# Ternary weight rows rounded to bf16 by GpSimd's DMA queue in an eight-core audio tower

## The chip, the cores and the metric

The kernel runs on all eight cores of one Trainium2 chip. Each core takes eight of the 64 sequences, cut into ten patches each, so 80 rows of 512 numbers, and every core needs all weights. The metric is the device time in microseconds of the slowest core. Engines are named as in the profile: PE is TensorE, PEld its weight load, DVE is VectorE, ACT is ScalarE, POOL is GpSimd, SP is SyncE. A small q behind a name (ACTq, SPq) is that engine's sequencer issuing a DMA.

## The reference

What is computed, cut to what matters (the four attentions and the mixture of experts are ordinary ones and only named):

```
h = patches @ tok_W.T + tok_b
h = h + attention_L0a(layernorm(h))
h = h + block_L0f(layernorm(h))            # attention, then 8 experts of 352
h = h + attention_L1(layernorm(h))
h = h + relu(layernorm(h) @ Q5(w_fc).T)**2 @ Q5(w_proj).T          # L1 MLP, 2048 wide
h = h + attention_L2(layernorm(h))
h = h + rms(silu(g) * u) @ T(w_proj).T     # L2 MLP, 2048 wide;  g, u = layernorm(h) @ T(w_gate_up).T
h = h + attention_L3(layernorm(h))
h = h + scaled MLP L3(layernorm(h))        # 1408 wide
```

Q5 and T quantise a weight in groups of 64 along its rows. Q5 tries 16 scales for each group and keeps the one of least squared error ("int5"). T is ternary: the scale is the mean magnitude of the group, and each weight becomes its sign times the scale, or zero when its magnitude is at most half the scale; the kernel takes the weight itself, rounded to bf16, off that result, and adds it again in the transposing matmul.

## The kernel before

Two lists of steps are written into one program. `steps` is the network itself, stage by stage. `quant` is the quantisation of the weights of the L1 and L2 MLPs, which depends on no activation and is spread beneath the stages ahead. Each engine executes its parts of both lists strictly in the order written; `ORDER` holds, for "pe", "act" and "dve", a list of runs that alternate between the two: so many slices of `steps`, so many of `quant`, and so on. POOL executes all of `quant` and then all of `steps`.

A job is a tile of 128 x 2048 weights. Jobs 0 to 7 are int5. The twelve ternary jobs, called T0 to T11 here, are four of the L2 down projection (T0 to T3) and eight of gate and up (T4 to T11, chunks 0, 4, 1, 5, 2, 6, 3, 7). They begin when the int5 ones end, one every three units of `ternary_units` (L1912 and on). Up of chunk c of the L2 MLP needs T(4+2c) and T(5+2c).

The path of one ternary job before the change:

- The natural weights (f32, 1 MB) are loaded into one of two `w_nat` buffers by a DMA that ACT issues at the end of `Narrow` of the job two ahead (`start_load`, L1366 and on).
- `Narrow` (ACT, L1748 and L1750) writes the magnitude `mag` and then a bf16 copy `w`, both 128 x 2048, from the f32 buffer, then issues the next load. It waits for the set of four bf16 rows (`w`, `mag`, `sign`, `more`; there are four sets) to be free, which is when the job four earlier has been stored to DRAM.
- `Magnitude` (DVE, L1763) takes the sign bits of `w`; it waits for `Narrow`.
- `FoldMagnitude` (PE, L1787; DVE, L1796 to L1801) sums magnitudes by group and makes scale and half scale; its PE part waits for `Magnitude`.
- `Half` 0 (DVE, L1821, L1822) and `Half` 1 (DVE, L1824, L1825) make the quantised rows less the weights.
- `TurnWeights` parts 0 to 3 (PE, L1704, L1705: eight matmuls of 128 columns each; ACT, L1710: a copy) transpose into `sign`. There is one bank for it, so a part waits until ACT has copied the last. T0 to T7 are then stored to DRAM (L1713) and loaded again by SP as slabs; T8 to T11 stay in SBUF.

Other steps that the prediction names: `Up` (L1133), `HidTurn` (L1214, L1224) and `Down` (L1264) are the MLPs; `Values` (L748 and L759 to L769) makes the values of an attention, and in L2, where heads are padded from 16 to 32 columns, POOL clears the pad of `vbuf` (L748). `SplitX` and the split after `HidTurn` (L376 to L382) cut an activation into three bf16 parts for the L2 MLP. `NormRows` and `NormTurn` (L450 to L554) are the layer norms. The scales of L3 are loaded into `w_nat` buffers by SP once the last `Narrow` has read them.

Of the kernel before, what the change touches and what calls it, by code (L numbers as in the profile page):

```python
# [27 lines left out]
SEQS, SEQ, D = 64, 10, 512  # L28
# [8 lines left out]
INT5_JOBS = 8  # L37
QMAX = 15.0
# [19 lines left out]
    ],  # L58
    "dve": [
# [86 lines left out]
def build(nc, ins, out):  # L146
    with ExitStack() as ctx:
# [83 lines left out]
        nat_in = [signal(f"nat_in{i}") for i in range(3)]  # L231
        stored = {n: [signal(f"stored_{n}_{i}") for i in range(4)] for n in stores}
# [91 lines left out]
        class Step:  # L324
# [3 lines left out]
            def pool(self, e): pass  # L328
# [402 lines left out]
        class Values(Step):  # L731
# [12 lines left out]
            def pool(self, e):  # L744
# [931 lines left out]
        class TurnWeights(Step):  # L1676
# [4 lines left out]
            def __init__(self, job, part):  # L1681
# [8 lines left out]
                elif part == 3:  # L1690
                    self.stored = job.stored = job.set.free = stored[job.matrix][job.number % 4].mark(16)
# [539 lines left out]
```

## Time and profile before

| | us |
|---|---|
| median of 3 runs | 815.06 |
| the runs | 814.0, 815.06, 826.17 |
| profiled execution, own time | 813.27 |
| its span, slowest core (core 0) | 811.5 |
| spans of the eight cores | 807.7 to 811.5 |

All durations below are from the profiled execution, core 0. The difference between its own time and its span, 1.8 us, lies around the instructions. Busy columns count time in which an engine executed something; a wait is not counted. In the chain of waits each line is a piece of the chain that ended last, with start, length and the instruction. The f32 matmuls are counted twice there (two passes each), so "x2" is one matmul of the code.

### The profile page before, as it was taken

The numbers are of one execution on the slowest core, as the hardware profiler recorded it, in microseconds if no ns is written. First come the engines' busy times: TensorE is split into PE (matmuls) and PEld (weight loads), VectorE is DVE, ScalarE is ACT, GpSimd is POOL, SyncE is SP. The second block draws the span as 40 slices with busy tenths as digits, with TensorE's granted clock in tenths as the row PEclk, the third lists the DMA queues.
The fourth block names the chain that finished last, engine by engine and source line by source line (L and its number), as shares of the span: only waits on it lengthen the run. The fifth ranks groups of instructions, "written<-read, shape, count | busy, mean of one in ns | idle before, by whom it ended". The sixth has DMA issues, their size and how long they took to land.

```text
span 811.5 us, 9191 instructions; the slowest of 8 cores (807.7 to 811.5 us)
## 1 busy us (share of the span) xinstructions
PE 665.4 (82%) x3283; PEld 317.6 (39%) x3283; DVE 681.5 (84%) x924; ACT 607.5 (75%) x632; POOL 18.7 (2%) x37
## 2 busy tenths in 40 slices
PE   4997997985775689899999989666997587977688
PEld 1333442421231334344444434223456555644343
DVE  4699999999999999899979989989768978965242
ACT  4999889898989989998998998894675466510110
POOL 4400000000000000000000000000000000000000
PEclk9999999998999999999999999997999698997699
DMA  7942032450140024146446425105879255588120
GB/s 209 309 160 97 1 133 75 146 165 0 61 140 1 0 54 139 55 150 209 149 147 211 132 96 214 48 0 189 281 201 278 98 181 192 169 274 261 40 78 9
DMA packets 41469, 108.58 MB, mean 134 GB/s; under 512 B 12064, under 2 KB 21072, under 8 KB 35792
## 3 DMA queue, kind: packets, MB, share of 16 engines
q1 hardware_dynamic: 16560, 77.58, 29.2%
q10 hardware_dynamic: 24864, 30.41, 12.0%
q8 instruction: 27, 0.44, 0.2%
q14 instruction: 18, 0.15, 0.1%
HBM read 96.28 MB, written 11.70 MB: 133 GB/s over the span
## 4 chain that ended last, share of the span: by engine, by line
PE 40%; DVE 37%; ACT 13%; issue 8%; DMA 1%; ACTq 0%; DVEq 0%
DVE errs L1589 15%; ACT w_err L1570 7%; PE bank L1133 7%; PE half L1545 6%; PE half L1552 6%; PE bank L1264 5%; PE bank L596 4%; ACT w_int L1507 3%; PE half L1133 2%; DVE compact L816 2%; PE bank L991 2%; DVE masked L812 1%; PE half L1542 1%; DVE w_int L1632 1%; PE half L1704 1%
## 5 line engine op out<-in xcount | busy, mean ns | idle before, releaser
L1589 DVE TENSOR_REDUCE errs<-w_err 128x32 f32<-128x2048 f32 x128 | 287.4, 2278 | 22.5 <-ACT w_err L1570 21.9
L1570 ACT ACTIVATE w_err<-half 128x1024 f32<-128x1024 f32 x256 | 252.8, 1057 | 32.4 <-PE half L1552 21.5
L1507 ACT ACTIVATE w_int<-w_ratio 128x2048 uint8<-128x2048 f32 x120 | 233.9, 1950 | 3.3 <-DVE w_ratio L1465 3.3
L1545 PE MATMUL half<-w_int,w_err 128*128 128x512 fp8e4 x480 | 147.8, 390 | 53.7 <-ACT w_err L1570 53.4
L1552 PE MATMUL half<-w_int,w_err 128*128 128x512 fp8e4 x512 | 157.1, 389 | 3.3 <-DVE w_int L1516 3.3
L1545 PEld LDWEIGHTS half<-w_int,w_err 128*128 128x128 bf16 x480 | 36.1, 99 | 150.2 <-ACT w_err L1570 123.2
L1552 PEld LDWEIGHTS half<-w_int,w_err 128*128 128x128 bf16 x512 | 50.7, 99 | 73.0 <-issue 14.3
L1133 PE MATMUL bank<-slab,xT 128*80 128x352 f32 (+1 forms) x176 | 62.5, 490 | 1.6 <-ACT xT L554 1.0
L596 PE MATMUL bank<-slab,xT 128*80 128x512 f32 (+4 forms) x128 | 51.3, 530 | 4.6 <-DVE rows L660 3.8
L991 PE MATMUL bank<-slab,oT 128*80 128x512 f32 x88 | 44.1, 628 | 2.7 <-ACT oT L926 2.7
L1264 PE MATMUL bank<-slab,hidT 128*80 128x512 f32 (+1 forms) x86 | 40.6, 593 | 0.0
L1542 PE MATMUL half<-w_ratio,c_ident 128*128 128x512 f32 x64 | 34.8, 670 | 4.3 <-ACT w_nat L1663 3.1
L1133 PEld LDWEIGHTS bank<-slab,xT 128*80 128x80 f32 x176 | 26.2, 154 | 26.1 <-issue 7.3
L596 PEld LDWEIGHTS bank<-slab,xT 128*80 128x80 f32 x128 | 19.2, 160 | 23.8 <-issue 17.6
L1704 PE MATMUL half<-ident,w_err 128*128 128x128 bf16 x144 | 22.0, 232 | 6.4 <-ACT w_err L1710 3.0
L1710 ACT CAST w_err<-half 128x512 bf16<-128x512 f32 x24 | 14.0, 585 | 14.7 <-PE half L1705 13.7
L991 PEld LDWEIGHTS bank<-slab,oT 128*80 128x80 f32 x88 | 13.1, 158 | 22.0 <-issue 14.7
L1704 PEld LDWEIGHTS half<-ident,w_err 128*128 128x128 bf16 x144 | 14.9, 105 | 15.9 <-issue 13.4
L1542 PEld LDWEIGHTS half<-w_ratio,c_ident 128*128 128x128 f32 x64 | 12.3, 210 | 19.9 <-issue 9.1
L919 PE MATMUL bank<-fullT,vbuf 80*64 80x80 f32 (+2 forms) x224 | 19.4, 265 | 0.6 <-ACT oT L926 0.6
L1465 DVE TENSOR_TENSOR w_ratio<-w_ratio,gstat 128x2048 f32<-128x2048 f32 x8 | 18.3, 2286 | 0.7 <-ACT w_ratio L1453 0.7
L554 ACT COPY xT<-bank 128x320 f32<-128x320 f32 x9 | 3.9, 430 | 20.1 <-PE bank L545 20.1
(276 smaller groups left out, 951.7 us busy)
## 6 DMA issues: line engine op xcount, KB each, us to landing
w_nat<-in_n_L_gu ACTq DMA_DIRECT2D x8, 1024.0 KB, 6.6
slab<-in_moe_d SPq DMA_DIRECT2D x8, 768.0 KB, 4.5
slab<-in_moe_g SPq DMA_DIRECT2D x8, 704.0 KB, 4.0
slab<-in_moe_u SPq DMA_DIRECT2D x8, 704.0 KB, 4.0
slab<-in_L0a_wq SPq DMA_DIRECT2D x4, 1024.0 KB, 15.1
slab<-in_L0a_wo SPq DMA_DIRECT2D x4, 1024.0 KB, 5.4
slab<-in_L0f_wq SPq DMA_DIRECT2D x4, 1024.0 KB, 4.7
slab<-in_L0f_wo SPq DMA_DIRECT2D x4, 1024.0 KB, 5.6
```

The costliest lines, as they stand in the source:

```text
L596: i = e.matmul(self.bank[0:T, c:c + n], src[0:kn, k, :], w[0:kn, k, :], start=(k == 0), stop=(k == len(kw) - 1))
L919: i = e.matmul(mix_bank.ap[p:p + dp, c * T:(c + 1) * T], vbuf[:, v * dp:(v + 1) * dp], self.turn.g[:, j, :], start=True, stop=True)
L991: i = e.matmul(self.bank[0:T, :], oT[:, self.at + c, :], self.slab.by_depth(D)[:, c, :], start=(self.at + c == 0), stop=(self.last and c = ...
L1133: i = e.matmul(o, x[:, k, :], rhs, start=(k == 0 and x is xs[0]), stop=(k == KC - 1 and x is xs[-1]))
L1264: i = e.matmul(acc_bank.ap[0:T, :], x[0:n, j, :], w[0:n, j, :], start=(self.first and j == 0 and x is xs[0]), stop=(self.last and j == len ...
L1507: e.activation(c.r, c.job.v, ACT.Relu, bias=QMAX, scale=-1.0 / c.n).then_inc(q_placed.sem, 1)
L1542: e.matmul(bank, ident[:, :], c.job.v[:, part], start=True, stop=False)
L1545: e.matmul(bank, take, c.before.r[:, part].bitcast(F8), start=False, stop=True, skip_group_check=True)
L1552: i = e.matmul(bank, add, c.r[:, part].bitcast(F8), start=False, stop=True, skip_group_check=c.k > 0)
L1570: e.activation(c.d[:, half * HALF:(half + 1) * HALF], halves[half][:, :], ACT.Square, bias=-c.lacks * c.n).then_inc(q_sq.sem, 1)
L1589: e.tensor_reduce(c.job.errs[:, c.k, :], by_group(c.d), AX, ALU.add).then_inc(q_read.sem, 1)
L1704: e.matmul(self.bank.ap[:, c:c + P], w[:, c:c + P], ident16[:, :], start=True, stop=False)
```

## The change

T2 to T11 no longer pass through `w_nat`. A new step `NarrowLoad`, executed by POOL, issues a DMA from the f32 weights in DRAM into the bf16 rows `w` of the set itself; the DMA rounds. T0 and T1 keep the old path (`NATURAL` is 10, eight int5 jobs and two). For the ten others `Narrow` is the magnitude alone, now read from bf16, and ACT issues no load. `Magnitude` waits for the arrival instead of `Narrow`, and PE's part of `FoldMagnitude` for `Narrow` instead of `Magnitude`.

A set's `free` is now the end of the transposing matmuls of the job that had it (`turned`), and the new `sign_free`, the landing of its store, is waited for by `Magnitude` alone, on DVE. The loads of T2 and T3 are issued after `Magnitude` of T1 in the list, which on POOL means as soon as the last int5 candidates have let go of the buffers; the load of T(j+4) is issued when Tj is transposed, five units ahead of its `Narrow`. The pad of `vbuf` in L2 is cleared by DVE, in the late part of `Values`. SP's load of the L3 scales waits for `Narrow` of T0 and T1. `ORDER` is written anew for all three engines.

```
+NATURAL = INT5_JOBS + 2
 ORDER = {
...
-            def pool(self, e):
+            def late_dve(self, e):
                 if self.pad:
                     e.wait_ge(*self.done)
...
-                at = n % 3 if n < INT5_JOBS + 2 else (INT5_JOBS + n % 2) % 3
...
+                at, self.half_in = n % 3, None
+                if n < NATURAL:
+                    self.buf = nat_bufs[at]
...
+                    arriving = nat_in[at]
+                else:
+                    arriving = set_in[n % 4]
+                self.in_sem, self.arrived = arriving.sem, arriving.mark(16)
...
+        class NarrowLoad(Step):
...
+            def pool(self, e):
+                job = self.job
+                for f in job.set_free:
+                    e.wait_ge(*f)
+                w = job.set.w
+                e.dma_start(w.rearrange("p (c i) -> p c i", i=D) if job.up else w, job.load).then_inc(job.in_sem, 16)
...
-                    self.stored = job.stored = job.set.free = stored[job.matrix][job.number % 4].mark(16)
+                    self.stored = job.stored = job.set.sign_free = stored[job.matrix][job.number % 4].mark(16)
+                    job.set.free = self.turned
...
             def act(self, e):
-                e.wait_ge(*self.job.arrived)
-                for f in self.free:
-                    e.wait_ge(*f)
-                e.activation(self.job.set.mag, self.job.w, ACT.Abs)
-                yield
-                e.copy(self.job.set.w, self.job.w).then_inc(t_narrow.sem, 1)
-
-                if self.next_job:
-                    self.next_job.start_load(e)
+                job = self.job
+                e.wait_ge(*job.arrived)
+                if job.number < NATURAL:
+                    for f in job.set_free:
+                        e.wait_ge(*f)
+                    e.activation(job.set.mag, job.w, ACT.Abs)
+                    yield
+                    e.copy(job.set.w, job.w).then_inc(t_narrow.sem, 1)
+                else:
+                    e.activation(job.set.mag, job.set.w, ACT.Abs).then_inc(t_narrow.sem, 1)
...
-                e.wait_ge(*self.job.narrow)
+                e.wait_ge(*(self.job.narrow if self.job.number < NATURAL else self.job.arrived))
+                if self.job.sign_free:
+                    e.wait_ge(*self.job.sign_free)
...
-                e.wait_ge(*self.job.split)
+                e.wait_ge(*self.job.narrow)
...
+                    elif at == 1 and j < 2:
+                        quant.append(Magnitude(jobs[INT5_JOBS + j]))
+                        if j == 1:
+                            for k in (2, 3):
+                                quant.append(NarrowLoad(Job(*todo[k])))
...
+                        if at == 7 and j + 4 < len(todo):
+                            quant.append(NarrowLoad(Job(*todo[j + 4])))
```

What the new `ORDER` does, read by laying its runs over the two lists. In the int5 part a few sums and candidates of jobs 2 and 7 stand some steps later or earlier. In the ternary part the quantisation stands further ahead of the network:

| stretch of `steps` | in it before | in it after |
|---|---|---|
| L1 MLP, up to its last Down (PE) | Fold T0 to T3, Turn T0 part 0 to T2 part 1 | Fold T0 to T4, Turn T0 part 0 to T2 part 3 |
| L1 MLP's sum to SplitX (DVE) | Half 1 of T3 to both of T7 (9 halves), 5 Magnitude, 5 Fold | both halves of T5 to T9 (10), 5 Magnitude, 6 Fold |
| first Up of the L2 MLP to its end (PE) | Turn T7 part 2 to T11 part 3 (18 parts), Fold T9 to T11 | Turn T10 part 0 to T11 part 3 (8 parts) |

In the L1 MLP, DVE now does both halves of T4 and Magnitude of T5 ahead of the sum that ends the MLP. In the L2 MLP the last part of T11 stands in Up of chunk 2, where before it stood in Up of chunk 3; and Down of chunk 1 stands behind Up of chunk 3, as before.

## Rows read from the trace of the kernel before

**Rows 1.** The page: busy time by engine.

```profile
PE 665.4 (82%) x3283; PEld 317.6 (39%) x3283; DVE 681.5 (84%) x924; ACT 607.5 (75%) x632; POOL 18.7 (2%) x37
```

**Rows 2.** Windows: length, busy PE, PEld, DVE, ACT, POOL, granted clock, DMA share, GB/s.

```profile
0.00:572.50 572.50, 470.22 (x1995) 202.59 (x1995) 522.92 (x596) 514.07 (x497) 18.47 (x36) 0.97 0.36 118
572.50:610.20 37.70, 37.58 (x224) 17.83 (x224) 25.46 (x41) 25.24 (x29) 0.00 (x0) 1.00 0.79 250
610.20:675.50 65.30, 45.05 (x467) 35.51 (x468) 57.37 (x130) 37.06 (x52) 0.20 (x1) 0.83 0.56 175
675.50:725.80 50.30, 46.92 (x352) 29.34 (x352) 41.13 (x68) 22.11 (x31) 0.00 (x0) 0.95 0.69 218
725.80:811.50 85.70, 65.62 (x246) 32.38 (x246) 34.66 (x92) 8.96 (x26) 0.00 (x0) 0.81 0.33 107
```

**Rows 3.** Timeline of ACT (start, length): one Narrow and its load's issue.

```profile
651.46 1.91 ACT L1748 ACTIVATE w_err<-w_nat 128x2048 bf16<-128x2048 f32 x1
653.27 1.89 ACT L1750 CAST w_err<-w_nat 128x2048 bf16<-128x2048 f32 x1
655.19 0.37 ACTq L1377 DMA_DIRECT2D w_nat<-in_n_L_gu  x1
```

**Rows 4.** Waits of DVE, 572.5 to 725.8 us: total, times, longest.

```profile
DVE gstat L1796 <- PE half L1787: 5.4, 4, 1.8
DVE w_err L1763 <- ACT w_err L1750: 3.2, 1, 3.2
...
DVE w_ratio L1763 <- ACT w_err L1750: 2.4, 2, 2.0
```

**Rows 5.** Timeline of PE in the L1 MLP: one Fold, one Turn part.

```profile
574.51 1.07 PE L1787 MATMUL half<-w_int,ident 128*128 128x128 bf16 x16
575.41 4.47 PE L1133 MATMUL bank<-slab,xT 128*80 128x512 f32 x10
...
582.62 0.22 PE L1704 MATMUL half<-ident,w_int 128*128 128x128 bf16 x1
...
583.07 1.04 PE L1133 MATMUL bank<-slab,xT 128*80 128x512 f32 x2
```

**Rows 6.** Chain of waits in the L1 MLP: a HidTurn, four slices of Down.

```profile
600.04 0.28 PE half L1214 x4
...
606.70 3.46 PE bank L1264 x8
```

**Rows 7.** Timeline of DVE: Magnitude, Fold's part, Half 0, Magnitude.

```profile
655.26 0.69 DVE L1763 TENSOR_SCALAR w_ratio<-w_err 128x2048 uint16<-128x2048 uint16 x1 [0.41 <-ACT w_err L1750]
...
660.10 0.29 DVE L1796 TENSOR_REDUCE gstat<-half 128x32 f32<-128x128 f32 x1 [1.75 <-PE half L1787]
...
660.73 1.23 DVE L1821 TENSOR_TENSOR w_ratio<-w_err,gstat 128x2048 bf16<-128x2048 bf16 x1
661.99 1.23 DVE L1822 TENSOR_TENSOR w_ratio<-w_ratio,gstat 128x2048 bf16<-128x2048 bf16 x1
664.87 0.69 DVE L1763 TENSOR_SCALAR w_int<-w_int 128x2048 uint16<-128x2048 uint16 x1 [1.65 <-ACT w_int L1750]
```

**Rows 8.** POOL's one instruction behind its first 30 us.

```profile
618.40 0.20 POOL L748 MEMSET vbuf<- 80x128 f32 x1 [588.36 <-PE bank L759]
```

**Rows 9.** Chain of waits in the L2 MLP: start, length, piece.

```profile
695.21 1.16 DVE row_out L1188
...
706.17 1.24 DVE w_ratio L1825
...
713.60 2.80 PE half L1133 x12
...
720.29 5.36 PE bank L1264 x24
```

**Rows 10.** The tile w_nat, 560 to 725 us (1 MB from ACT's queue).

```profile
DMA to landing us min/median/max: 4.3/6.8/10.0
```

**Rows 11.** The line L1713: the stores of T0 to T7.

```profile
DMA to landing us min/median/max: 2.6/4.9/10.0
```

More of the change, by code:

```diff
@@ L231, in build @@
         nat_in = [signal(f"nat_in{i}") for i in range(3)]
+        set_in = [signal(f"set_in{i}") for i in range(4)]
         stored = {n: [signal(f"stored_{n}_{i}") for i in range(4)] for n in stores}
@@ L1378, in start_load, with take_set @@
                             ).then_inc(self.in_sem, 16)
+            def take_set(self):
+                self.set = sets.next()
+                self.sign_free = self.set.sign_free
+                self.set_free = [self.set.free] if self.set.free else [b.free for b in self.set.holders if b.free]
             def store_view(self, ap):
@@ L1667, in late_act, with __init__ @@
                     e.dma_start(self.job.store, self.job.store_view(self.job.w)).then_inc(self.stored[0], 16)
+        class NarrowLoad(Step):
+            def __init__(self, job):
+                self.job = job
+                job.take_set()
+            def pool(self, e):
[4 more added lines that the diff above has]
+                e.dma_start(w.rearrange("p (c i) -> p c i", i=D) if job.up else w, job.load).then_inc(job.in_sem, 16)
         class JobLoad(Step):
@@ L1720, in __init__ @@
             def __init__(self, aps, holders):
-                self.holders, self.free = holders, None
+                self.holders, self.free, self.sign_free = holders, None, None
                 self.w, self.mag, self.sign, self.more = [
@@ L1735, in build @@
         class Narrow(Step):
-            next_job = None
             def __init__(self, job):
-                job.set = sets.next()
                 self.job = job
-                self.free = [job.set.free] if job.set.free else [b.free for b in job.set.holders if b.free]
-                job.narrow = job.buf.free = t_narrow.mark()
-            def act(self, e):
-                e.wait_ge(*self.job.arrived)
-                for f in self.free:
-                    e.wait_ge(*f)
-                e.activation(self.job.set.mag, self.job.w, ACT.Abs)
-                yield
-                e.copy(self.job.set.w, self.job.w).then_inc(t_narrow.sem, 1)
-                if self.next_job:
-                    self.next_job.start_load(e)
+                if job.number < NATURAL:
+                    job.take_set()
+                job.narrow = t_narrow.mark()
+                if job.number < NATURAL:
+                    job.buf.free = job.narrow
+            def act(self, e):
+                job = self.job
+                e.wait_ge(*job.arrived)
+                if job.number < NATURAL:
+                    for f in job.set_free:
[5 more added lines that the diff above has]
+                    e.activation(job.set.mag, job.set.w, ACT.Abs).then_inc(t_narrow.sem, 1)
         class Magnitude(Step):
@@ L1925, in ternary_units @@
                     if at == 0:
-                        narrow = Narrow(jobs[INT5_JOBS + j])
-                        quant.append(narrow)
-                        if j + 2 < len(todo):
-                            narrow.next_job = Job(*todo[j + 2])
+                        quant.append(Narrow(jobs[INT5_JOBS + j]))
+                    elif at == 1 and j < 2:
[3 more added lines that the diff above has]
+                                quant.append(NarrowLoad(Job(*todo[k])))
                     elif at == 1:
@@ L2049, in build @@
         l3_loaded = Vectors(pairs=[(s, ins[n_]) for s, n_ in zip(l3_scales, ("l3_gate_s", "l3_up_s"))],
-                            after=[job.narrow for job in jobs[-2:]] + [jobs[INT5_JOBS - 1].slab.read])
+                            after=[job.narrow for job in jobs[INT5_JOBS:NATURAL]] + [jobs[INT5_JOBS - 1].slab.read])
         n = Norm(h[:, :], D, xT, written, "ln_rms", vec, 1e-24 / D, late=3)
```

7 lines of the change are left out of this document (2 added, 5 removed), and 24 rows, old and new, of the table ORDER.

## The prediction

> **What bounds the kernel now.** I read the page first, then a table of windows by stage, then waits, timelines and the chain inside the stages that the change touches. The page shows PE, DVE and ACT busy for 75 to 84% of the span, POOL for 2% [rows 1]; shares over the whole span say little, as the table shows. Up to 572.5 us DVE is busy for 523 of 572 us: the int5 search, which the change leaves alone. Behind 725.8 us no quantisation is left, and nothing changes. What is in play are 153.3 us in three stages, each with another limit [rows 2]:
>
> - L1 MLP, 37.7 us: PE is busy for 37.58 of them. Every matmul of the quantisation in this stage lengthens it.
> - L2 attention, 65.3 us: DVE is busy for 57.4, PE for 45.1 at a granted clock of 0.83, ACT for 37.1. DVE limits.
> - L2 MLP, 50.3 us: PE 46.9, DVE 41.1, ACT 22.1. The chain shows that PE isn't the real limit: from 695.2 to 707.4 us it runs on DVE, and 3.8 us more go between the end of Up at 716.4 and Down at 720.3 [rows 9].
>
> ACT limits none of them by its sum (84.4 of 153.3 us). It does by order: DVE waited 3.2 + 2.4 us for the second half of `Narrow` and 1.65 more at 664.87 [rows 4, 7], and 5.4 us for the Fold's matmuls, which stand behind Magnitude and so behind the same copy. So removed ACT time isn't worth its sum; it is worth those waits, and a quantisation that runs further ahead.
>
> **What is taken from ACT.** The copy costs 1.92 us from start to start of what follows (653.27 to 655.19), the issue of the load 0.37 us [rows 3]. Ten of each: 22.9 us of ACT's 84. Abs stays, ten times; the trace has it from f32 only, at 1.91 us for 2048 columns. From bf16 it could cost between 0.69 us, as the 16-bit Magnitude of the same tile does on DVE [rows 7], and 1.91; I take 1.91, the same engine's row. With ACT off the path the difference is nothing.
>
> **L1 MLP (PE bound).** A Fold costs PE 0.90 us (574.51 to 575.41), a Turn part 0.45 (582.62 to 583.07) [rows 5]. One Fold and two parts more before the last Down: 0.90 + 2 x 0.45 = 1.8 us. Then DVE: behind the Fold of T4 six slices of Down remain, 0.86 us each (four in 3.46 [rows 6]), 5.2 us. Meanwhile DVE does the Fold's part (0.63), Half 0 and 1 of T4 (4.9) and Magnitude of T5 (0.65), 6.2 us by the spacing of [rows 7]; the sum that ends the MLP comes 1.0 us late. Stage: +2.8 us.
>
> **L2 attention (DVE bound).** One half and one Fold's part more: 2.5 + 0.6 = 3.1 us [rows 7]. The pad: POOL's memset took 0.20 us [rows 8], so +0.2 on DVE, and with it a wait for the four matmuls of Values, behind which Heads is queued on DVE: 0 if those are done, 1.1 us if DVE arrives with Values just begun (it is four small matmuls); I take 0.3. Against this go the waits for the copy in this stage: 0.41 + 1.65 in front of Magnitude and 1.75 in front of the Fold's reduction [rows 7], 3.8 us. Sum -0.2. PE has ten Turn parts in the last piece of the attention where it had six or seven, each with an ACT copy before the next, so I round to +0.2.
>
> **L2 MLP.** Taken out of PE: ten Turn parts and three Folds, 10 x 0.45 + 3 x 0.90 = 7.2 us; from DVE five or six halves, which were the 12 us piece of the chain. What then remains on PE: 96 matmuls of Up and 48 of Down at 0.22 (24 in 5.36 [rows 9]), 31.4 us; four HidTurn 1.1 (0.28 each [rows 6]); eight Turn parts 3.6. The last part of T11 comes in Up of chunk 2, so Up of chunk 3 waits for nothing, and Down of chunk 1 (2.6 us) fills the hole that stood ahead of 720.29. I add 1.5 for Turn T11 part 0, which stands a fixed 6.5 us behind the first Up while DVE has gate work (1.16 [rows 9] and a shorter pass) and two halves (4.9) there, 0.5 in front of the last Down, and 2 for small gaps: 40.1 us against 50.3. Stage: -10.2.
>
> **What is hidden.** POOL's ten issues stand beside nothing: POOL has 0.2 us of work behind its start [rows 8]. Its queue holds only NarrowLoads in order, each behind the transposition of the set's last job, which comes in that order anyway. The wait on `sign_free` is in DVE's queue, ahead of all of DVE; stores landed in 2.6 to 10.0 us [rows 11] and Magnitude of T(j+4) is six units or some 15 us behind the store's issue: nothing, unless a store takes 15. The landing of the loads is what the trace doesn't show. Nearest rows: 4.3 to 10.0 us, median 6.8, for the same megabyte from ACT's queue [rows 10]; half the bytes are written, so below could be 4. The tightest place is T5: its load starts when T1 is transposed, and from there PE has five parts, two Folds, four slices of Down and a HidTurn (7.8 us), then DVE 3.1 us before Magnitude of T5 is due: 11 us. Elsewhere four jobs of about 11.5 us share a cycle of which processing takes some 27 us, so a landing up to 19 us is covered. I take 7 to 9 us: covered. Int5 sums moved by a few steps: 0, within 1 us either way.
>
> **Sum.** +2.8 + 0.2 - 10.2 = -7.2 us on the profiled execution's own 813.27, so 806.1. The median of the runs lies 1.8 us above that execution, so I forecast 807.9 us.
>
> **Rivals.**
> - *The attention gives too.* On its chain the copy also delays main-stream ACT work; if two copies and issues there (2 x 2.3) count beyond the DVE waits, and the L1 MLP's late sum (1.0) doesn't appear: 5.6 us more, 802 us. For it: ACT's parts are strictly in order. Against: DVE is 88% busy there and gets more work.
> - *The gain is taken back.* DVE's 3.3 us more in the attention are paid in full, and the L2 MLP gives only PE's 7.2: +2.8 + 3.3 - 7.2 = -1.1, so 814 us. For it: DVE's share. Against: the waits of [rows 4] have one cause.
> - *Loads come late (slower).* POOL's queue lands a rounding megabyte slower than ACT's: this decides from 11 us at T5 and from 19 us everywhere. At 21 us T5 costs 10 us, because DVE is held ahead of the L1 MLP's sum; the later cycles 2 us each, two of them, and the stall isn't won back by the L2 MLP: +14 on the forecast, 822 us. One way to get there: POOL might be held up by DVE while it prepares a DMA. DVE works without gaps for long here, and in the new order one block in the attention is five halves, three Magnitudes and two Folds' parts: 5 x 2.5 + 3 x 0.65 + 2 x 0.63 = 15.7 us; held for all of it, a load lands in 7 + 15.7 = 23 us, past both points. Held for one Magnitude (0.69) it isn't late at all. For it: the profile has no such DMA. Against: three times the median of the same bytes is needed. The Trainium skill (SBUF — State Buffer, section Who interferes with whom) states a rule against this change: GpSimd's descriptor generation is starved while a DVE instruction runs in a mode that takes the port pair they share, and a tensor_tensor has no such mode. By that rule the candidate is Magnitude, and the time is the forecast's; no run here shows it yet, and so the longer hold keeps its chance.
> - *It doesn't do what it says:* the values rounded by DMA reach the same buffers, and the waits are on arrival; I see no way in which ACT's copy could remain. No chance of its own.
>
> **Chances.** Forecast 0.50 (804 to 812), attention gives too 0.17, taken back 0.20, late 0.13. The range reaches from 799 to 821: most of the first rival and the nearer half of the late one. By more than 2% (16.3 us, about what a measurement of this kernel can tell from no change) faster, below 798.8: only the far end of the first rival, 0.06. Slower, above 831.4: landings of some 30 us, 0.03. Within: 0.91.
>
> **What would show it.** ACT's L1750 group falls from 12 to 2, its busy time by 19 us; a queue of POOL's with 10 MB read and 5 written; waits of Magnitude for ACT gone; L1 MLP about 40.5 us, attention 65.5, L2 MLP 40. Wrong would make it: Magnitude or Abs waiting for a DMA (late loads), an attention of 68 us or more (taken back), an L2 MLP above 45 us, or DVE instructions longer than 1.22 us where POOL's queue works.

## The result: slower by 0.6%, and what the profile after shows

| | before | changed |
|---|---|---|
| median of 10 runs, us | 815.54 | 821.42 |
| lowest, highest | 814.0, 858.86 | 813.68, 824.15 |
| ratio to before (95% interval) | | 1.0057 (1.0032 to 1.0081) |
| the profiled execution | 813.27 | 823.89 |

The kernel is unchanged within 2%, but the interval excludes 1: it is slower, where the forecast was 807.9 us with a range of 799 to 821. Every median here and below is over all executions of a kernel, but a ratio compares only those in which no die is over 1% longer than the other at a lower clock and the time is within 1.5% of the kernel's fastest, so the two can point in opposite ways.

The page of the profile after is that of core 3. Its busy line and DMA queues answer to [rows 1]:

```profile
PE 687.0 (84%) x3283; PEld 329.1 (40%) x3283; DVE 682.3 (83%) x925; ACT 592.2 (72%) x622; POOL 25.6 (3%) x46
...
q1 hardware_dynamic: 16560, 77.58, 29.6%
q10 hardware_dynamic: 20352, 19.92, 8.5%
q0 software_dynamic: 4512, 5.24, 5.1%
```

ACT lost ten instructions, DVE gained the pad, and q0 is POOL's new queue (its MB are the bf16 bytes written). PE of core 3 is busy for 21.6 us more with the same 3283 instructions than PE of core 0 was before. The view of the cores says where:

```profile
core 0: 809.0 us, clock 0.933
core 1: 808.6 us, clock 0.940
core 2: 818.7 us, clock 0.914
core 3: 821.9 us, clock 0.908
core 4: 810.6 us, clock 0.940
...
core 7: 810.0 us, clock 0.945
```

Six cores end at 808.6 to 810.6 us, where before's slowest ended at 811.5. Cores 2 and 3 end 8 to 13 us later, at a lower clock. The metric is the slowest of eight cores, so the stages are read on core 0 and the clock apart from them. Windows of core 0, cut at the first and behind the last matmul of each of the two MLPs, answer to [rows 2]:

```profile
0.00:567.20 567.20, 471.78 (x1995) 202.48 (x1995) 522.81 (x596) 512.06 (x496) 19.66 (x38) 0.96 0.37 115
567.20:613.60 46.40, 41.81 (x264) 20.93 (x264) 33.37 (x52) 22.84 (x28) 2.24 (x3) 0.96 0.83 206
613.60:681.50 67.90, 53.48 (x558) 41.99 (x556) 61.39 (x137) 36.02 (x57) 3.74 (x5) 0.81 0.75 169
681.50:719.90 38.40, 37.38 (x227) 21.68 (x225) 29.14 (x51) 8.90 (x16) 0.00 (x0) 0.97 0.60 170
719.90:809.00 89.10, 68.41 (x246) 32.15 (x246) 34.69 (x92) 8.96 (x26) 0.00 (x0) 0.80 0.36 118
```

From here on a stage runs from one copy of xT on ACT to the next, a mark that every core and kernel has. A core has "full clock" if its mean granted clock over the run is above 0.928.

| us | before, core 0 (all cores) | changed, core 0 (full clock) |
|---|---|---|
| L1 MLP starts | 572.1 (569.5 to 573.3) | 566.7 (565.9 to 570.3) |
| L1 MLP | 41.3 (41.1 to 42.7) | 50.7 (49.6 to 54.8) |
| L2 attention | 59.7 (59.6 to 59.9) | 60.6 (60.4 to 64.1) |
| L2 MLP | 55.9 (55.9) | 45.1 (45.1 to 46.2) |

The L2 MLP gave 10.8 us and the int5 part 5.4, and the L1 MLP took 9.4. Behind the last copy of this table core 0 takes 85.9 us where it took 82.5: from 777 us to its end the granted clock of cores 0 and 1 is 0.81, and that of core 0 was 0.98 in its last 28.5 us before. The other full-clock cores take 80.9 to 81.6 us there (80.0 to 82.5 before). In the window of the L1 MLP PE stands idle for 4.6 of 46.4 us, where it had 0.1 of 37.7. The chain of waits of core 0 names two causes, both DMAs:

```profile
554.63 5.22 DMA L_fc_store<-w_nat
559.87 15.97 DMA w_nat<-in_n_L_dn
...
577.68 1.75 ACT w_err L1779
579.47 0.59 ACT row_tmp L1150
580.09 0.69 DVE row_out L1179
...
601.38 10.05 DMA L_dn_store<-w_err
611.55 0.69 DVE w_err L1793
612.24 1.15 DVE w_int L1854
613.45 1.11 issue
614.55 0.75 DVE h L1297
```

Its waits price the first one:

```profile
DVE row_out L1179 <- ACT row_tmp L1150: 9.7, 2, 7.8
...
ACT w_err L1777 <- DMA w_nat<-in_n_L_dn: 4.3, 1, 4.3
```

T1's own load, still in f32 from ACT's queue, takes 16 us where this megabyte took 7 [rows 10]. ACT's Narrow of T1 waits for it, and the MLP's own `row_tmp` is queued behind Narrow. The second is `sign_free`: Magnitude of T5 waits for the store of T1, and the sum h stands behind it on DVE. The DMA view of 553 to 600 us has what runs beside these:

```profile
slab<-L_pr_store SPq DMA_DIRECT2D x4, 1024.0 KB, 16.2
...
w_err<-in_n_L_dn POOLq DMA_DIRECT2D x2, 512.0 KB, 14.2
w_nat<-in_n_L_dn ACTq DMA_DIRECT2D x1, 1024.0 KB, 16.0
```

SP's four slab loads landed in 6.4 us in the same stretch before, in 16.2 now: POOL's two loads of T2 and T3, issued at 555, share the engines with them. The stores of `L_dn` are hit most: that of T1 lands in 10.0 to 13.5 us on the full-clock cores, where it took 7.0 to 12.9 on the eight cores before. Line 1739, the stores, on cores 0 and 4 of the changed kernel, answers to [rows 11]:

```profile
DMA to landing us min/median/max: 4.4/7.3/13.7
...
DMA to landing us min/median/max: 4.6/6.3/16.3
```

That POOL is held up by DVE is not what happened. In 626 to 648 us of core 0 DVE is busy for 20.94 of 22 us. The loads issued there took POOL their usual time and landed in 10.2 and 8.7 us (timeline, then DMA view):

```profile
628.80 0.78 POOL L1692 DMA_DIRECT2D w_int<-in_n_L_gu  x1 [7.46 <-PE half L1731]
638.38 0.74 POOL L1692 DMA_DIRECT2D w_err<-in_n_L_gu  x1 [8.80 <-PE half L1731]
```

```profile
w_int<-in_n_L_gu POOLq DMA_DIRECT2D x1, 512.0 KB, 10.2
w_err<-in_n_L_gu POOLq DMA_DIRECT2D x1, 512.0 KB, 8.7
```

The Trainium skill (SBUF — State Buffer, section Who interferes with whom) lets only a DVE instruction that takes the shared port pair starve descriptor generation. The trace agrees: Halves of 1.22 us, which are tensor_tensor, held neither of these two issues, and DVE's own durations stayed as before (errors 2.28 us, Halves 1.22, Magnitude 0.69).

### The profile page after: what moved, and what is told of

Its sections match the earlier page's. It is cut to its first block, busy times and chain, and to the rows that moved or that the text cites. A ratio compares the mean times of both kernels' runs of the same rounds, so it can differ in the third digit from the quotient of the medians.

```text
span 821.9 us, 9178 instructions; the slowest of 8 cores (808.6 to 821.9 us)
## 1 busy us (share of the span) xinstructions
PE 687.0 (84%) x3283; PEld 329.1 (40%) x3283; DVE 682.3 (83%) x925; ACT 592.2 (72%) x622; POOL 25.6 (3%) x46
## 4 chain that ended last, share of the span: by engine, by line
PE 50%; DVE 21%; ACT 13%; issue 8%; DMA 7%; ACTq 0%; POOL 0%; DVEq 0%; POOLq 0%
PE half L1556 9%; PE half L1563 9%; ACT w_err L1581 7%; PE bank L1136 7%; DVE errs L1600 6%; PE bank L599 6%; PE bank L1267 4%; PE bank L994 3%; ACT w_int L1518 2%; PE half L1553 2%; DMA w_nat<-in_n_L_dn 2%; PE half L1136 2%; PE bank L762 1%; DMA L_dn_store<-w_err 1%; DMA w_nat<-in_n_L_pr 1%
## 5 line engine op out<-in xcount | busy, mean ns | idle before, releaser
L1556 PE MATMUL half<-w_int,w_err 128*128 128x512 fp8e4 x480 | 154.4, 405 | 50.2 <-ACT w_err L1581 49.9
L1563 PE MATMUL half<-w_int,w_err 128*128 128x512 fp8e4 x512 | 163.8, 404 | 4.7 <-DVE w_int L1527 4.7
L1556 PEld LDWEIGHTS half<-w_int,w_err 128*128 128x128 bf16 x480 | 40.0, 101 | 145.6 <-ACT w_err L1581 103.9
L1563 PEld LDWEIGHTS half<-w_int,w_err 128*128 128x128 bf16 x512 | 52.4, 103 | 80.3 <-issue 35.4
L599 PE MATMUL bank<-slab,xT 128*80 128x512 f32 (+4 forms) x128 | 56.4, 575 | 0.8 <-ACT xT L557 0.8
L994 PE MATMUL bank<-slab,oT 128*80 128x512 f32 x88 | 46.4, 655 | 2.2 <-ACT oT L929 2.2
L1267 PE MATMUL bank<-slab,hidT 128*80 128x512 f32 (+1 forms) x86 | 42.5, 610 | 0.0
L1136 PEld LDWEIGHTS bank<-slab,xT 128*80 128x80 f32 x176 | 27.0, 156 | 28.3 <-issue 9.8
L599 PEld LDWEIGHTS bank<-slab,xT 128*80 128x80 f32 x128 | 20.9, 172 | 22.6 <-issue 17.4
L1730 PEld LDWEIGHTS half<-ident,w_err 128*128 128x128 bf16 x144 | 15.3, 108 | 17.9 <-issue 11.7
L548 PE MATMUL bank<-c_ident,normed_row 80*128 80x80 f32 x36 | 4.8, 259 | 17.4 <-DVE normed_row L497 6.8
```

The costliest lines, as they stand in the source:

```text
L599: i = e.matmul(self.bank[0:T, c:c + n], src[0:kn, k, :], w[0:kn, k, :], start=(k == 0), stop=(k == len(kw) - 1))
L994: i = e.matmul(self.bank[0:T, :], oT[:, self.at + c, :], self.slab.by_depth(D)[:, c, :], start=(self.at + c == 0), stop=(self.last and c = ...
L1136: i = e.matmul(o, x[:, k, :], rhs, start=(k == 0 and x is xs[0]), stop=(k == KC - 1 and x is xs[-1]))
L1267: i = e.matmul(acc_bank.ap[0:T, :], x[0:n, j, :], w[0:n, j, :], start=(self.first and j == 0 and x is xs[0]), stop=(self.last and j == len ...
L1556: e.matmul(bank, take, c.before.r[:, part].bitcast(F8), start=False, stop=True, skip_group_check=True)
L1563: i = e.matmul(bank, add, c.r[:, part].bitcast(F8), start=False, stop=True, skip_group_check=c.k > 0)
```

## The experiments

Fifteen kernels, each timed in 5 rounds beside the kernel before, in four groups on four chips (a group's kernels share one chip, so they are compared within it). Besides the median I count, over each kernel's runs within 2% of its fastest, the core runs with a mean granted clock of 0.928 or less ("low clock"), and take mean and spread (standard deviation) of the spans of the others. A core run is one core in one execution. Those of one execution are not independent, since the low clock mostly comes to both cores of a pair, so where it matters the executions are counted too. The first row is the measurement of the result above, whose chip is not on record.

| kernel (group) | median us | ratio, 95% interval | full clock: mean, spread | low clock |
|---|---|---|---|---|
| changed kernel | 821.4 | 1.0057 (1.0032 to 1.0081) | 809.5, 4.1 | 22 of 80 |
| loads_wait (1) | 815.2 | 0.9985 (0.9972 to 0.9998) | 805.6, 4.6 | 8 of 104 |
| sign_late (1) | 823.0 | 1.0065 (1.0038 to 1.0093) | 807.5, 2.8 | 36 of 96 |
| old_order (1) | 818.8 | 1.0024 (1.0009 to 1.0038) | 812.3, 2.6 | 2 of 96 |
| loads_on_act (1) | 840.3 | 1.0302 (1.0282 to 1.0323) | 830.9, 1.7 | 15 of 40 |
| both_waits (2) | 820.7 | 0.9923 (0.988 to 0.9965) | 802.4, 1.8 | 26 of 80 |
| both_head_old (2) | 809.2 | 0.9926 (0.9904 to 0.9948) | 805.1, 2.0 | 0 of 72 |
| both_tail_old (2) | 824.2 | 1.0107 (1.0085 to 1.013) | 807.7, 1.8 | 14 of 32 |
| store_rule (2) | 827.9 | 1.0138 (1.0113 to 1.0163) | 814.4, 4.7 | 26 of 48 |
| head_old (3) | 819.7 | 1.003 (1.0005 to 1.0055) | 808.7, 5.0 | 0 of 88 |
| head_sign (3) | 815.0 | 0.9975 (0.9948 to 1.0002) | 807.3, 3.0 | 0 of 80 |
| both_int5_old (3) | 815.4 | 0.9991 (0.9968 to 1.0015) | 808.5, 3.2 | 0 of 88 |
| before_head_new (3) | 818.0 | 1.0012 (0.9981 to 1.0042) | 812.0, 1.7 | 10 of 88 |
| both_last_old (4) | 815.6 | 0.9943 (0.9913 to 0.9972) | 807.0, 3.0 | 8 of 80 |
| both_early_old (4) | 816.3 | 0.9962 (0.9914 to 1.001) | 804.6, 3.3 | 10 of 56 |
| both_late_head (4) | 810.8 | 0.9896 (0.9861 to 0.9931) | 805.1, 2.2 | 0 of 40 |

The kernel before has 1 of 208, 0 of 136, 8 of 256 and 2 of 112 in the four groups (the 8 are two executions in which a whole die had it), with medians of 815.9, 816.3, 815.7 and 818.4 us, means of 811.2, 810.8, 810.9 and 811.4 us, and spreads of 2.0, 1.9, 2.2 and 3.2.

### Group 1: the two late DMAs, the order, the loads

**loads_wait.** POOL waits for T1's load ahead of those of T2 and T3.

```diff
                 for f in job.set_free:
                     e.wait_ge(*f)
+                if job.number < NATURAL + 2:
+                    e.wait_ge(*jobs[NATURAL - 1].arrived)
                 w = job.set.w
```

> One edit: POOL's loads of T2 and T3 wait until T1's own load has landed (in the changed kernel they start 5 us before it and T1 takes 16 us for what took 7 before). Theory A, collision of loads: T1 lands in 7 to 10 us, the L1 MLP of core 0 (from one copy of xT to the next, 50.7 us in the changed kernel, 41.3 before) shrinks by 4 to 6 us to about 45 to 47, and the cores with full clock end at 803 to 806 instead of 809 to 810. Theory B, the order puts too much quantisation into the L1 MLP, whatever the loads do: stays at 50 to 51 us. Theory C, the wait of Magnitude for the store of the set's last job holds DVE: this edit leaves it, so at most a part is won and h of the L1 MLP still comes right behind a store's landing.

The full-clock mean of 805.6 is theory A's. The median is 6.2 us under the changed kernel's, and not by that alone: three of 13 executions have a core at low clock, where eight of ten had. The L1 MLP is not as A had it: 45.5 us on core 1, 50.6 on core 0, 57.9 on core 5. The chains of core 1 and, below the gap, core 5 show what remained:

```profile
597.08 10.22 DMA L_dn_store<-w_err
607.42 0.69 DVE w_err L1795
608.12 1.15 DVE w_int L1856
609.32 1.11 issue
610.43 0.75 DVE h L1297
...
598.68 22.55 DMA L_dn_store<-w_err
621.35 0.69 DVE w_err L1795
622.05 1.14 DVE w_int L1856
623.25 1.11 issue
624.36 0.75 DVE h L1297
```

Read the two columns of numbers: the same store of T1 lands in 10 us on one core and in 22.6 on another, and h follows it at a fixed 3.1 us. That is theory C on top of A.

**sign_late.** Magnitude of T4 to T11 becomes empty, and Half 1 does its work.

```diff
                 else:
+                    if self.job.sign_free:
+                        e.wait_ge(*self.job.sign_free)
+                        step(e.tensor_scalar(s.sign.bitcast(U16), s.w.bitcast(U16), 0x8000, None, ALU.bitwise_and))
                     step(e.tensor_tensor(s.more.bitcast(U16), s.more.bitcast(U16), s.sign.bitcast(U16), ALU.bitwise_or))
```

> One edit: Magnitude of T4 to T11 moves into Half 1 of the same job, where its result is first needed, and with it the wait for the store (same work on DVE, 0.69 us each, a few slices later). Theory C: the L1 MLP gets shorter by what the wait cost, 0.2 us on core 0 and about 4 us on cores whose store of T1 lands after 11 us; 49 to 50.5 us on core 0. Theory A (collision of loads) and B (order): within 0.5 us of 50.7 on core 0. A stall of DVE at Half 1 for the store would speak against moving it.

In the profiled execution only cores 6 and 7 have full clock, with L1 MLPs of 49.6 and 46.9 us (51.6 and 54.8 in the changed kernel): 2 and 8 us less. Theory C explains 1.5 and 3.6 of that, the waits for the store on these cores of the changed kernel; the rest it does not explain, and these are two cores of one execution. Core 0 (52.4) is at low clock and says nothing. The spread falls to 2.8, the mean by 2.0. The median doesn't fall: 36 of 96 core runs are at low clock, in 11 of 12 executions, which no edit here had aimed at. Its order is that of loads_wait, on the same chip, with three of 13: the waits have a part in the clock too, and which part was not tested.

**old_order.** The lists in ORDER give the sequence of the kernel before; nothing else is changed.

> The changed kernel's loads, buffers and waits, with the order of before on PE, ACT and DVE (Narrow of T2 to T11 is one piece where it was two). Theory A: T2 and T3 are still loaded beside T1's load and the slabs, so the L1 MLP still loses some 4 us or more against 41.3. Theory B: the L1 MLP is back at 41 to 42.5 us. Both: the L2 MLP keeps most of its 56 us (at most 4 us less, since ACT's copies are gone), and the last int5 job ends as late as before (564.6 us for its dequantisation on core 0, 561.7 in the changed kernel) if that gain came from the order.

L1 MLP 41.0 to 42.9 us, starting at 569.5 to 573.9: theory B's numbers, so with the old order the late DMAs do no harm there. A said they would anyway, and was wrong in that: they cost only where the order puts their waits ahead of main-stream work. The L2 MLP is at 56.7 to 60.9 us on full-clock cores, without the gain of 4 us that I had allowed for, and the whole is slower than before.

**loads_on_act.** NarrowLoad goes, Narrow copies and starts a load again.

```diff
+                e.activation(job.set.mag, job.w, ACT.Abs)
+                yield
+                e.copy(job.set.w, job.w).then_inc(t_narrow.sem, 1)
+                if self.next_job:
+                    self.next_job.start_load(e)
-                    e.activation(job.set.mag, job.set.w, ACT.Abs).then_inc(t_narrow.sem, 1)
```

> The changed kernel's order, free rule and waits, with all loads in f32 from ACT's queue and ACT's copy to bf16 back behind each Abs (T2's load starts when T0 is narrowed, as before). Theory A: no POOL load beside T1's, T1 lands in about 7 us, and the L1 MLP is 43 to 46 us. Theory B: 50 us or more, since ACT has four more copies in it. Both: the attention grows by 2 to 4 us against the changed kernel's 60.6 (copies on ACT ahead of main-stream work), and the L2 MLP stays within 2 us of 45.1. If cores lose clock in the first 180 us here as often as in the changed kernel, POOL's DMAs have no part in it.

Both theories missed: L1 MLP 63.8 and attention 73.9 us on core 0. Its longest wait on DVE there is the one that the change had removed:

```profile
DVE w_err L1791 <- ACT w_err L1777: 8.4, 2, 7.0
```

The new order is worth its gain only with the copies off ACT. The L2 MLP has it (45.5 us) because by then the quantisation is over. This run has no load from POOL and still 15 of 40 core runs at low clock (four of them by a hair, at 0.926 to 0.928), and its profile has cores 2 and 3 at 0.81 of full speed, so POOL's DMAs are no condition for that.

### Group 2: both waits, the head and the tail of the order, the store rule

**both_waits.** The two edits of loads_wait and sign_late together.

> Both edits on the changed kernel: POOL's loads of T2 and T3 wait for T1's own load to land, and Magnitude of T4 to T11, with its wait for the store, moves into Half 1. Theory A (the L1 MLP loses by DMAs that land late under instructions that stand ahead of the main stream: T1's load 16 us, T1's store 10 to 22 us): L1 MLP 44 to 47 us on every core with full clock, its spread between cores under 2 us (49.6 to 54.8 in the changed kernel, 45.5 to 57.9 with the loads' wait alone), these cores end at 802 us on average (809.5 and 805.6). Theory B (the order's work in that stage): 49 us or more. Theory D (what raises the slowest core are pairs of cores that stay at the lower clock level for some 165 us, on top of A): they end at 813 to 820 us here too, and the median of the runs stays above 810.

The L1 MLP is 45.0 to 45.3 us on all six full-clock cores, and the mean is 802.4 with a spread of 1.8: theory A in the sizes that it gave. Against before's 810.8 that is -8.4 us; the forecast for the change was -7.2. Yet the median is 820.7 against before's 816.3: theory D. Eight of the ten executions counted have a pair of cores at low clock. Windows of both_waits, core 6 and below the gap core 2 (the last three numbers are granted clock, DMA share and GB/s):

```profile
566.00:600.00 34.00, 33.48 (x182) 17.21 (x181) 24.09 (x44) 19.74 (x23) 2.03 (x3) 0.81 0.86 218
...
692.00:724.00 32.00, 32.00 (x180) 18.58 (x179) 19.95 (x29) 8.05 (x14) 0.00 (x0) 0.82 0.44 123
...
566.00:600.00 34.00, 32.41 (x221) 16.69 (x219) 27.17 (x50) 22.33 (x27) 2.83 (x4) 1.00 0.91 224
...
692.00:724.00 32.00, 26.93 (x156) 15.74 (x155) 22.37 (x57) 5.73 (x11) 0.00 (x0) 0.96 0.76 243
```

In the same 34 us core 2 gets through 221 matmuls and core 6 through 182. On cores 6 and 7 the granted clock is 0.81 or lower from 564 to 723 us, and their L1 MLP, attention and L2 MLP take 50.7, 67.2 and 50.2 us on core 6, against 45.1, 62.7 and 46.0 on core 2.

**both_head_old, both_tail_old.** The order of before up to the third chunk of the L1 MLP's Up with the new one behind it, and the reverse. The head on ACT, as runs of main-stream and quantisation slices in turn:

```diff
-        2, 4, 2, 4, 3, 4, 2, 4, 3, 8, 3, 20, 7, 7, 2, 4, 4, 5, 5, 5, 2, 5, 8, 27, 5, 15,
+        2, 4, 2, 4, 3, 16, 2, 2, 3, 10, 3, 12, 7, 7, 6, 6, 5, 9, 4, 18, 5, 15,
```

> both_waits with the order of before up to the third chunk of the L1 MLP's Up: the quantisation of T0 and T1 goes back into the int5 tail, the rest is as in the changed kernel. Theory D1 (the lower clock from 565 us on comes with the new head, in which PE has no low stretch between 500 and 570 us): few core runs at the lower clock, as with the old order (2 of 96), where the changed kernel had 22 of 80. D2 (the dense later part brings it): as many as in both_waits. In both: the L1 MLP starts at 571 to 573 us instead of 566 to 568, and is 4 to 5 us shorter than in both_waits, so that full cores end within 1.5 us of both_waits.

> both_waits with the new order up to there and the order of before behind it. The L1 MLP starts at 566 to 568 us; the L2 MLP is back at 56 to 58 us, so full cores end some 8 to 10 us later than in both_waits. D1: core runs at the lower clock as often as in both_waits; D2: few.

D1: no low clock in nine executions with the old head (72 core runs), and some in all four of both_tail_old with the new one (14 of 32), on one chip. The old head costs 2.7 us on the full-clock mean (1.5 expected): the MLP starts at 569.2 to 572.6 us and lasts 43.8. both_head_old is faster than before on its chip in ratio and in median, by less than 1%, and so the first version that beats the kernel before in both. both_tail_old has the L2 MLP back at 56.5 to 58.0 us, but loses only 5.3 us, since with the old tail the L1 MLP (42.5 us on most cores) and the attention (59.9) are each some 3 us shorter.

**store_rule.**

```diff
-                    self.stored = job.stored = job.set.sign_free = stored[job.matrix][job.number % 4].mark(16)
-                    job.set.free = self.turned
+                    self.stored = job.stored = job.set.free = stored[job.matrix][job.number % 4].mark(16)
```

> The changed kernel, with the rows of a set free when its last job is stored, as before (POOL waits for the store, DVE doesn't). Theory A: the store of T1 no longer runs beside the load of T5 and lands in 10 us or less on most cores, DVE has no wait for it, and the load of T5 lands 10 to 20 us later than in the changed kernel (some 8 us landing behind the store). If that is late for T5, Abs or Magnitude of T5 waits for the load in the L1 MLP, which then stays at 50 us or more; if it is not, the L1 MLP is 46 to 49 us. My estimate is late: 52 us, and full cores end at 809 to 812.

Late it was, and the mean is 814.4 where I expected 809 to 812. In its chain on core 0 the store lands in 5.4 us and the load follows it:

```profile
603.98 5.35 DMA L_dn_store<-w_err
609.61 7.69 DMA w_err<-in_n_L_gu
```

The two full-clock cores of that execution have L1 MLPs of 50.7 and 56.2 us. So half of the change was right: freeing the rows at the transposition saves what the load would wait. And the store is slow because of what runs beside it: this kernel's stores land in 2.8, 4.1 and 8.7 us (lowest, median, highest), the changed kernel's on the same core in 4.4, 7.3 and 13.7. Over all eight cores the highest is 7.5 to 8.7 us here and 13.5 to 16.3 there; in both_waits, on the chip of this kernel, it is 10.9 to 19.0.

### Group 3: the head alone

**head_old.** The changed kernel with the head as in the diff of both_head_old, and no edit to the waits.

> The changed kernel with one edit: the order of before on PE, ACT and DVE up to the third chunk of the L1 MLP's Up (T0 and T1 quantised in the int5 tail), both waits as in the changed kernel. If the lower clock comes with the new head (D1): no more than 3% of core runs at it, where the changed kernel had 22 of 80. The late DMAs stay, at least the store of T1 ahead of Magnitude of T5: L1 MLP 46 to 52 us with a spread of several us between cores, full cores end at 808 to 811 with a spread (standard deviation) of 3 us or more. So the median of the runs is 813 to 817, between the 821.4 of the changed kernel and the 809.2 with both waits mended as well.

No low clock in 88, and still 819.7, where I expected 813 to 817: the spread of 5.0 us is enough, since the highest of eight cores counts. The profiled L1 MLPs run from 44.0 (core 5, store of T1 10.1 us) to 50.8 us (core 4, store 15.7).

**head_sign.** head_old with the diff of sign_late.

> head_old with Magnitude of T4 to T11 and its wait for the store moved into Half 1; the loads of T2 and T3 don't wait for T1's. If the collision at T1's load matters with this head too: full cores end 2 to 4 us later than the 805.1 with both waits mended. If the earlier load of T1 (ACT issues it before the int5 tail's quantisation, not in it) has taken that collision away: within 1 us of 805.1, and the median of the runs is 808 to 811. I take the second at two to one, since the spread of the L1 MLP in that kernel was 0.1 us.

By the number it is the first alternative, at which I had put one in three: 2.2 us above the 805.1, which is another chip's (before has 810.9 and 810.8 us on the two). But the place is another. The L1 MLP is 44.8 to 45.7 us on all cores, and the attention 61.3 to 68.2. In the chain of its core 6 the issue of T3's store stands still in ACT's queue (0.52 us for the same line in head_old at 600.67):

```profile
622.81 8.61 ACTq L1739
```

The profile has issues of over 3 us of that line on cores 1, 3 and 6 here, on four cores of both_last_old, two of both_early_old, one each of both_int5_old and both_head_old, and none in both_late_head, both_waits, the changed kernel or before. What holds it there was not tested.

**both_int5_old.** both_waits with the int5 steps of the head moved back, T0's and T1's steps not. Its last part on ACT:

```diff
-        2, 4, 2, 4, 3, 4, 2, 4, 3, 8, 3, 20, 7, 7, 2, 4, 4, 5, 5,
+        2, 4, 2, 4, 3, 16, 2, 2, 3, 10, 3, 12, 7, 7, 6, 5, 5,
```

> both_waits with half of the head put back: the int5 steps stand where they stood before, the quantisation of T0 and T1 stands as in the changed kernel. If T0's and T1's quantisation in the L1 MLP's start brings the lower clock: as often as in both_waits (26 of 80 core runs). If the int5 steps' new places do (the L1 attention comes 12 to 21 slices earlier among them): at most 3%. The L1 MLP starts at 566 to 569 us if T0 and T1 alone had lengthened the int5 stage, at 571 to 573 if the int5 steps had.

0 of 88, and a start at 570.0 to 573.5 us. The int5 steps' new places shorten the int5 part, and T0 and T1 do not. T0's and T1's new places alone don't bring the low clock.

**before_head_new.** The kernel before with the diff of both_head_old the other way round.

> The kernel before, loads in f32 by ACT and all else as it was, with the order of the changed kernel up to the third chunk of the L1 MLP's Up. Full cores: the L1 MLP starts at 566 to 568 us and lasts 45 to 47, so that its end is within 1.5 us of before, and they end at 809 to 812. If the head alone brings the lower clock (no DMA of POOL's in this kernel): 10% or more of core runs at it, and a median of 818 or more. If POOL's DMAs or the later part are needed for it too: at most 3%, and a median of 814 to 817.

10 of 88 at low clock with no POOL load and the old loads and buffers, in four of 11 executions and always on cores 4 to 7; its own group's kernel before has 8 of 256, in two of 32. The median of 818.0 is at the edge of the 818 that I had named. L1 MLP from 568.2 us on, 44.3 on most cores, ended at 612.5 to 614.4: the head alone moves work into the MLP and gains nothing.

### Group 4: which half of the head

**both_last_old, both_early_old, both_late_head.** The first has the diff of both_int5_old on both_waits, without the early int5 steps. The second has those alone; on ACT:

```diff
-        14, 3, 5, 2, 4, 2, 35, 3, 2, 3, 14, 2, 10,
+        14, 3, 2, 2, 7, 2, 33, 6, 18, 2, 10,
```

The third is both_head_old with that diff undone.

> both_waits with the int5 steps of the last job alone as before (beside the L1 attention, behind 500 us); the early int5 steps and T0 and T1 as in the changed kernel. If the last job's places bring the lower clock: at most 3% of core runs at it, and the L1 MLP starts at 570 to 573 us, as in both_int5_old. If the early ones do: about a quarter of core runs, as in both_waits.

> both_waits with the early int5 steps as before and the last job's as in the changed kernel. The mirror of both_last_old: if the last job's places bring the lower clock, about a quarter of core runs at it and the L1 MLP starting at 566 to 569 us; if the early ones do, at most 3%. Full cores end within 1 us of the 802.4 of both_waits in either case.

> both_head_old with the early int5 steps as in the changed kernel (that is, both_last_old with T0 and T1 back in the int5 tail as well). No lower clock if the last job's places bring it. Full cores end within 1 us of the 805.1 of both_head_old, and the median of the runs is 808 to 811: the early moves showed no time of their own, since each job's dequantisation up to 506 us ends at the same time in both kernels.

The first two do not decide: 8 of 80 and 10 of 56 (three executions of ten and three of seven), less than both_waits on its chip and more than 2 of 112 for before on this one. With the last job's int5 steps back, none of the 0.81 stretches in the profile starts at 564 us (they start at 27 and at 674), but that is one execution. The start of the L1 MLP (569.9 to 573.9 on cores without an early low stretch, against 567.7 to 570.2) puts the shorter int5 part on the last job's steps. both_late_head, with the last job, T0 and T1 as before, has none in 40, which are five executions, and the lowest ratio, 0.9896, with 810.8 against before's 818.4 us on its chip. Its interval overlaps that of both_head_old, so it is not shown to be better.

## Why the prediction was wrong, step by step

Three things make 821.4 of 815.8, by medians over the executions counted above (for before I take the runs of group 1, where each lists all its cores; their chip need not be that of the changed kernel's). The mean of the full-clock cores fell from 811.2 to 809.5 (-1.7). The highest full-clock core of a run stood 2.8 us above that mean (814.0 in the median run) and stands 5.5 above it (815.0): +2.7. And the median of the runs over that highest core rose from 1.8 to 6.4: +4.6, the low clock. Together +5.6. The forecast had nothing for the last two, and they are more than the whole rise.

- **L1 MLP, +2.8: the term that failed most.** On core 0 it was +9.4. Its count of matmuls and Halves was sound once the int5 part is taken with it: with both waits mended the MLP ends at 612.6 to 615.1 us, against 611.8 to 614.4 before. What failed is the paragraph "What is hidden". It took the landings of before [rows 10, 11] for a stretch in which the change puts another queue beside them. "Nothing, unless a store takes 15" was off too: the waits of loads_wait put the point at 10 us (landings of 10.2, 11.9, 15.3 and 22.6 us gave waits of 0.4, 2.0, 5.1 and 12.7). In the changed kernel this wait is 0.2 us on core 0 and up to 3.6 on core 7; T1's load is the larger part.
- **The loads of T2 and T3.** I asked when a load of POOL's is late, and never what it does to others. They themselves were late for nothing; T1's load, in another queue, went from 7 to 16 us.
- **Int5 part, 0 within 1 us: missed.** It gave 3 to 5 us by the moved steps of the last job, most of which the MLP behind it took again as work.
- **L2 attention, +0.2.** +0.9 on core 0, 0.6 to 4.2 on others. The pad waits 0.9 us for its matmuls on core 0 and 2.2 to 3.0 on the other full-clock cores (0.3 taken). The rival "taken back" is refuted as a whole, since the L2 MLP gave its full share.
- **L2 MLP, -10.2: right in size.** -10.8 on core 0, and 9.7 to 10.8 on the others with full clock. One term of it was misadded: 144 matmuls at 0.22 are 31.7 us, not 31.4.
- **Behind 725.8 us, "nothing changes": missed on two cores.** By its work the part did not change, but on cores 0 and 1 it took 85.9 and 86.5 us, against 82.5 and 80.1, with the clock at 0.81 from 777 us on.
- **What ACT sheds: right.** Abs from bf16 takes 1.91 us, the copies went from 12 to 2, and ACT's busy time on core 0 falls by 18.7 us (607.45 to 588.78). The waits of Magnitude for ACT are gone but for one of T0, 0.6 us.
- **The rival "loads come late (slower)", 822 us at 0.13,** gave nearly the measured time by a mechanism that did not make it: POOL is not held, and its loads of T4 to T11 landed in 8.4 to 8.7 us by the medians of their two groups on core 0. The DMA that holds DVE at T5 is the store, not the load. The sign that the prediction named did appear in small: on four of the six full-clock cores one Abs waited 0.6 to 1.9 us for such a load. The longest is that of the last job on core 4, where the attention was 4.2 us longer than before: that load landed 10.0 us after its issue, so it was late because it was issued late, behind the transposition of T7.
- **Sum and median.** "The median lies 1.8 us above that execution" carried over a spread between cores and a clock that the change alters. The profile of one execution of before, in which all eight cores stay within 4 us at one clock, could not show this; that the metric is a maximum could have been priced.

Shown by edits on one chip each: with the head of before no execution of both_head_old has the low clock and with the new one eight of ten of both_waits do, and the stores of store_rule, which do not run beside the load into their own set, land in at most 8.7 us where both_waits has 10.9 to 19.0 as the highest of each core. That the two late DMAs cost the L1 MLP 4.3 us or more is shown by both_waits (45.0 to 45.3 us on its full-clock cores, against 49.6 to 54.8), with chips that need not be the same. The new head is not enough by itself, since loads_wait has the low clock in three of 13 executions. Open: which part of the head brings it, what the waits have to do with it, and how. Open too is why only some executions and some pairs of cores get it.

## What to carry to other kernels

A DMA moved to another queue is free for its own consumer and not for its neighbours: list every wait whose landing time comes from the old traffic, look at what stands behind it on its engine, and put such a wait right before the instruction that needs it. Where the time is the slowest of eight cores, compare the spread and the clock of the cores before the stages; a kernel that was 8 us ahead on the average full-clock core was 4 behind in the median.

## What the hardware did that I had not expected

- **A third clock level, mostly in pairs of cores.** Beside 1.2 and 2.4 GHz the traces have stretches at 0.81 of full speed, as in the windows of both_waits above. In the profiled execution of seven kernels with the new head, and in none with the old one, one to three pairs of cores (0 and 1, 2 and 3, ...) drop to it at 563 to 566 us, when the last int5 job ends and the L1 MLP begins, and come back at 722 to 725. PE was busy for 44.8 of the 64 us ahead of that on such a core, and for 44.6 on one that kept its clock (both_waits, cores 6 and 2), so its own busy time does not tell them apart. On the means such a core ends 9 us (changed kernel) to 15 us (both_waits: 817.4 against 802.4) later. The profiled changed kernel is not among the seven: its cores 2 and 3 have it from 29 to 191 us, long before the steps of T0 and T1, and cores 0 and 1 from 777 to the end. Two cores of old_order have it from 626 to 786, so the old head does not exclude it. The Trainium skill (TensorE: Matmul & The Clock Gate, section Seeing it yourself) knows a third state at 13/16 of the clock, 0.81, and has it taken by a whole die. The trace agrees with the ratio and not with the die: in both_waits cores 6 and 7 had it, cores 4 and 5 of the same die did not.
- **A store beside POOL's load takes over twice as long:** in loads_wait the store of T1, half a megabyte, lands in up to 22.6 us. In store_rule, without that load beside it, it lands in 5.0 to 7.0 us on the eight cores, and before in 7.0 to 12.9.
- **An issue can block.** The store's issue on ACT's queue, mostly 0.5 us, took 3.2 to 9.4 us on some cores, with the attention's own ACT work behind it in the same queue.
